# Folding a depthwise convolution into a projection, and moving normalisation work off VectorE

**Profiler page.** One profiled execution on the slowest core, in us unless ns is written; L12 is line 12 of the kernel. 1 busy time (PEld: TensorE's weight loads), 2 busy tenths in 40 slices (PEclk: granted clock), 3 DMA queues, 4 the chain that ended last, 5 costly groups with the idle time before them and its releaser, 6 DMA issues. The chain is left out here.

```text
span 6484.6 us, 101048 instructions
## 1 busy us (share of the span) xinstructions
PE 4991.9 (77%) x30082; PEld 2824.9 (44%) x30082; DVE 4759.5 (73%) x8618; ACT 3670.3 (57%) x5729; POOL 2283.8 (35%) x1375
## 2 busy tenths in 40 slices
PE   8978888878888788888888885777677767777666
PEld 2335555555555555555555551333333333333332
DVE  2037777667777677776776764989999999999997
ACT  4546666656666566665666663555555555555554
POOL 0011111111111111111111114666666666666665
PEclk9889999999999999999999996888888888888888
DMA  9953333323333333333333321332332223323332
GB/s 106 109 60 48 46 45 45 46 42 45 45 46 47 46 45 45 45 45 46 45 45 45 45 38 56 103 103 97 102 100 100 97 97 101 105 97 100 107 103 86
DMA packets 355010, 449.16 MB, mean 69 GB/s; under 512 B 45079, under 2 KB 288704, under 8 KB 354848
## 3 DMA queue, kind: packets, MB, share of 16 engines
q1 hardware_dynamic: 354848, 447.41, 36.2%
HBM read 282.94 MB, written 9.38 MB: 45 GB/s over the span
## 5 line engine op out<-in xcount | busy, mean ns | idle before, releaser
L1136 POOL TENSOR_TENSOR arena<-arena 128x916 f32<-128x916 f32 x512 | 1126.2, 2203 | 761.9 <-DVE arena L1470 584.7
L1374 ACT ACTIVATE ps<-arena 128x456 f32<-128x456 f32 x1024 | 650.1, 641 | 1085.1 <-DVE arena L1470 1083.7
L727 ACT ACTIVATE arena<-ps 128x788 f32<-128x788 f32 (+1 forms) x1024 | 843.0, 823 | 681.6 <-PE ps L650 680.9
L1470 DVE TENSOR_TENSOR_SCAN arena<-ps,arena 128x458 f32<-128x458 f32 x1024 | 1077.8, 1093 | 84.4 <-issue 40.9
L823 DVE TENSOR_REDUCE arena<-ps 128x4 f32<-128x788 f32 (+1 forms) x1024 | 991.8, 969 | 193.9 <-PE ps L631 193.4
L524 POOL TENSOR_SCALAR arena<-arena 128x788 bf16<-128x788 f32 x128 | 109.3, 854 | 2769.6 <-ACT arena L715 2769.6
L650 PE MATMUL ps<-arena 128*128 128x197 bf16 (+1 forms) x4096 | 800.4, 250 | 1.9 <-issue 1.9
L648 PE MATMUL ps<-arena 96*128 96x197 bf16 (+1 forms) x4096 | 798.8, 250 | 0.9 <-ACT arena L727 0.8
L1248 PE MATMUL ps<-arena 128*128 128x458 bf16 x1024 | 297.6, 373 | 427.0 <-DVE arena L1478 427.0
L1478 DVE TENSOR_TENSOR arena<-arena,ps 128x916 f32<-128x916 f32 x512 | 555.6, 1085 | 53.2 <-PE ps L1248 52.3
L631 PE MATMUL ps<-arena 96*128 96x197 bf16 (+1 forms) x4096 | 530.3, 252 | 81.5 <-DVE arena L823 62.5
(11 more groups left out here) (195 smaller groups left out, 8955.4 us busy)
## 6 DMA issues: line engine op xcount, KB each, us to landing
arena<-brows SPq DMA_DIRECT2D x512, 458.0 KB, 3.8
arena<-arena SPq DMA_DIRECT2D x1536, 98.5 KB, 4.2
arena<-in_x SPq DMA_DIRECT2D x192, 196.0 KB, 19.5
out<-arena SPq DMA_DIRECT2D x32, 128.0 KB
out<-arena SPq DMA_DIRECT2D x32, 101.0 KB
brows<-arena SPq DMA_DIRECT2D x32, 57.2 KB, 1.8
arena<-in_txt SPq DMA_DIRECT2D x32, 32.0 KB, 3.3
arena<-in_L_tok_qkv_w SPq DMA_DIRECT2D x4, 192.0 KB
```

Source lines behind the costliest of these rows:

```text
L727: sc.activation(probs[0:KT[t], ap, t].rearrange("p (a b) n -> p a (b n)", a=2), ps[0:KT[t], 2:4, 0:2 * NT], ACT.Exp).then_inc(sems["a_exp" ...
L1136: pool.tensor_tensor(flat(inp[:, n % 2]), flat(du[:, par]), flat(brep[:, n % RING]), ALU.mult).then_inc(sems["m_inp"], 1)
L1374: sc.activation(images(ps[:, k, 0:S2])[:, :, 1:S], images(delta[:, par, k])[:, :, 1:S], ACT.Exp, scale=amat[:, n:n + 1]).then_inc(sems["m_ ...
L1470: dve.tensor_tensor_scan(state[:, n % 2, k], ps[:, k, 0:S2], inp[:, n % 2, k], 0.0, ALU.mult, ALU.add).then_inc(sems["m_scan"], 1)
```

**Starting point.**

| | before |
|---|---|
| time, median of 3 | 6484.45 us (6475.12 to 6489.14) |
| the profiled execution's own time | 6486.4 us |
| its span in the profile | 6484.6 us |
| DVE busy | 4759.5 us (73%) |
| PE busy (weight loads apart) | 4991.9 us (77%) |
| ACT busy | 3670.3 us (57%) |
| POOL busy | 2283.8 us (35%) |

**Computes.**

```python
h = concatenate([layernorm(h, norm_w, norm_b), txt], axis=1)
h = h + attn(_layernorm(h))          # _layernorm: no weights
h = h + ffn(_layernorm(h))
# attn(x):
skip = x
xn = (x - mean(x)) * rsqrt(var(x) + EPS) * ln_g + ln_b     # the inner normalisation
xin, z = split(xn @ W_proj, 2)
# direction(u), for xin and for xin flipped in time:
u = softplus(causal_dwconv(u, conv_w, conv_b))             # 4 taps per channel
dt, B, C = split(u @ W_x);  delta = softplus(dt @ W_dt + b_dt)
state = exp(delta * A) * state + delta * B * u             # 16 states per channel
y = sum_n state * C + u * D
return (x1 + x2) * silu(z) + skip
# ffn(x): gelu(x W1^T + b1) W2^T + b2, W1 and W2 triangular
```

**Patch.** The four taps of the convolution no longer run on DVE. For each tap a weight matrix (the projection scaled by that tap, `wck`) is made once ahead of the stage, and PE adds up four shifted matmuls per direction in PSUM, with one small matmul that corrects the first three columns for the bias; ACT evicts straight into the convolution's result. The projection becomes `xz0`, `xz1` (the two directions) and `xz2` (the gate). The inner normalisation's own mean and variance matmuls go: its variance is worked out on ACT from that of the normalisation ahead of it. The residual `k_res` goes from DVE to POOL. The output norm's bias add goes from DVE to ACT (`n_bias`), its mean matmul goes. The residual of the gate is no longer added on DVE: PE adds it up in PSUM, in `f_center` and once more in `f_2`. `BETWEEN` is laid out anew. The core of the diff:

```diff
-        NORMS = ("n_center", "n_var", "n_norm", "txt", "k_center", "k_var", "k_norm", "g_center", "g_var", "g_norm")
-        INNER = ("xz", "conv0", "conv1", "conv2", "conv3", "su1", "su2", "su_err", "su3", "dbc", "dt", "split0", "split1",
+        s_w3, s_set, s_set2, s_mm3, s_ev3, s_neg, s_zero3, s_tap = (sem(n_) for n_ in "s_w3 s_set s_set2 s_mm3 s_ev3 s_neg s_zero3 s_tap".split())
+
+        NORMS = ("n_sq", "n_var", "n_norm", "n_bias", "txt", "k_center", "k_var", "k_norm", "k_yn")
+        INNER = ("xz0", "xz1", "xz2", "su1", "su2", "su_err", "su3", "dbc", "dt", "split0", "split1",
                  "split2", "split3", "sd1", "sd2", "sd_err", "sd3", "du", "z1", "z2", "z_arg", "z3", "z_gate")
         POST = ("gate", "f_center", "f_var", "f_norm", "f_1", "f_2", "f_add", "f_T")
-        BETWEEN = (("xz",), ("conv0", "conv1"), ("gate", "conv2", "conv3"), ("f_center", "su1"), ("f_var", "su2"),
-                   ("f_norm", "su_err"), ("f_1", "su3", "z1"), ("dbc", "z2"), ("dt", "n_center", "split0"),
-                   ("n_var", "f_2", "sd1", "split1"), ("f_add", "n_norm", "txt", "sd2", "split2", "z_arg"),
-                   ("f_T", "k_center", "sd_err", "split3"), ("k_var", "sd3"), ("k_norm", "du"), ("g_center", "z3"),
-                   ("g_var", "z_gate", "g_norm"))
+        BETWEEN = (("xz0", "xz1"), ("xz2", "su1"), ("gate", "su2"), ("f_center", "su_err"), ("f_var", "su3"),
+                   ("f_norm", "dbc"), ("f_1", "z1", "split0"), ("dt", "z2", "split1"), ("n_sq", "sd1", "split2"),
+                   ("n_var", "f_2", "sd2", "split3"), ("f_add", "n_norm", "n_bias", "txt", "sd_err", "z_arg"),
+                   ("f_T", "k_center", "sd3"), ("k_var", "du"), ("k_norm", "z3"), ("k_yn",), ("z_gate",))
...
+                    if name == "k_norm":
+                        done(pool, "k_normed", u)
+                        passed(pool)
+                        pool.tensor_tensor(images(hu(u), NT), images(hc)[:, :, 0:NT], images(skip)[:, :, 0:NT], ALU.add)
+                        pool.tensor_tensor(tu(u), images(hc)[:, :, NT:S], images(skip)[:, :, NT:S], ALU.add).then_inc(sems["k_res"], 1)
+                    elif name in ("su1", "sd1"):
...
-                    if name == "n_center":
-
-                        done(pe, "f_gelu", shift(u, -3))
-                        done(pe, "xz_out", shift(u, -1))
-                        center_of(hu(u), "n")
-                    elif name == "n_var":
+                    if name == "n_var":
                         done(pe, "dt_out", shift(u, -1), 1)
                         var_of(T2, "n", u)
                     elif name == "txt":
                         pe.wait_ge(s_txt[par], VD(u, 1))
-                        done(pe, "n_logged", u)
+                        done(pe, "n_scaled", u)
                         pe.transpose(ps[:, 7, 0:P], txt_rows[:, par, :], ident[:, :]).then_inc(sems["n_txt"], 1)
                     elif name == "k_center":
+                        done(pe, "f_gelu", shift(u, -3))
+                        done(pe, "xz_out", shift(u, -1), 0)
                         done(pe, "n_normed", u)
                         done(pe, "n_txt_out", u)
-                        center_of(hc, "k")
+                        pe.matmul(ps[:, 6, 0:S2], center[:, :], hc, start=True, stop=True).then_inc(sems["k_centered"], 1)
                     elif name == "k_var":
                         var_of(S2, "k", u)
-                    elif name == "g_center":
-                        done(pe, "k_normed", u)
-                        center_of(skip, "g")
-                    elif name == "g_var":
-                        var_of(S2, "g", u)
-                    elif name == "xz":
+                    elif name in ("xz0", "xz1"):
+                        j = int(name[2])
                         done(pe, "g_normed", u)
-                        for k in range(2):
-                            last = pe.matmul(ps[:, 6 + k, 0:S2], wp_f[:, k * D:(k + 1) * D], yn, start=True, stop=True)
-                        last.then_inc(sems["xz_mm"], 1)
+                        for k in range(TAPS):
+                            src = yn[:, :, k:k + S] if j == 0 else yn[:, ::-1, 2 * PADW - k:2 * PADW - k + S][:, :, ::-1]
+                            pe.matmul(ps[:, 6 + j, 0:S2], wck[:, k], src, start=(k == 0), stop=False)
+                        pe.matmul(images(ps[:, 6 + j, 0:S2])[:, :, 0:TAPS - 1], ident[:, :], edge, start=False, stop=True).then_inc(sems["xz_mm"], 1)
+                    elif name == "xz2":
+                        done(pe, "f_rows", shift(u, -3))
+                        pe.matmul(ps[:, 5, 0:S2], wp_f[:, D:2 * D], yn[:, :, PADW:PADW + S], start=True, stop=True).then_inc(sems["xz_mm"], 1)
...
                     elif name == "f_center":
-                        done(pe, "f_added", u)
+                        done(pe, "f_gated", u)
+                        done(pe, "k_res", u)

                         if not isinstance(u[0], int) or u[0] < PAIRS - 1:
-                            done(pe, "xz_out", shift(u, 2))
-                        done(pe, "f_rows", shift(u, -1))
-                        center_of(h1, "f")
+                            done(pe, "xz_out", shift(u, 2), 1)
+                        pe.matmul(ps[:, 6, 0:S2], center[:, :], h1, start=True, stop=False)
+                        o = images(ps[:, 6, 0:S2])
+                        pe.matmul(o[:, :, 0:NT], center[:, :], images(hu(u), NT), start=False, stop=False)
+                        pe.matmul(o[:, :, NT:S], center[:, :], tu(u), start=False, stop=True).then_inc(sems["f_centered"], 1)
                     elif name == "f_var":
                         var_of(S2, "f", u)
                     elif name == "f_1":
                         done(pe, "f_normed", u)
-                        pe.matmul(ps[:, 6, 0:S2], w1T, yn, start=True, stop=True).then_inc(sems["f_mm1"], 1)
+                        pe.matmul(ps[:, 6, 0:S2], w1T, ynf, start=True, stop=True).then_inc(sems["f_mm1"], 1)
                     elif name == "f_2":
                         done(pe, "f_gelu", u)
                         if not isinstance(u[0], int) or u[0] < PAIRS - 1:
                             done(pe, "dt_out", shift(u, 2), 1)
-                        pe.matmul(ps[:, 5, 0:S2], w2T, gl, start=True, stop=True).then_inc(sems["f_mm2"], 1)
+                        o = images(ps[:, 5, 0:S2])
+                        pe.matmul(ps[:, 5, 0:S2], w2T, gl, start=True, stop=False)
+                        pe.matmul(ps[:, 5, 0:S2], ident[:, :], h1, start=False, stop=False)
+                        pe.matmul(o[:, :, 0:NT], ident[:, :], images(hu(u), NT), start=False, stop=False)
+                        pe.matmul(o[:, :, NT:S], ident[:, :], tu(u), start=False, stop=True).then_inc(sems["f_mm2"], 1)
...
-                    if name in ("n_center", "k_center", "g_center", "f_center"):
-                        squared(T2 if name[0] == "n" else S2, name[0], u)
-                    elif name in ("n_var", "k_var", "g_var", "f_var"):
-                        rstd(T2 if name[0] == "n" else S2, name[0], u)
-                    elif name == "xz":
-                        done(sc, "xz_mm", u)
-                        done(sc, "conv_step", shift(u, -2), 2 * TAPS - 1)
+                    if name == "n_sq":
+                        sc.activation(sq3[:, 0:T2], hu(u), ACT.Square).then_inc(sems["n_squared"], 1)
+                    elif name in ("k_center", "f_center"):
+                        squared(S2, name[0], u)
+                    elif name == "f_var":
+                        rstd(S2, "f", u)
+                    elif name == "n_var":
+                        v = ps[:, 7, 0:T2]
+                        done(sc, "n_vared", u)
+                        sc.activation(v, v, ACT.Ln, bias=eps_col[:, :]).then_inc(sems["n_logged"], 1)
+                        done(sc, "n_logged", u)
+                        sc.activation(v, v, ACT.Exp, scale=-0.5).then_inc(sems["n_rstd"], 1)
+                    elif name == "n_bias":
+                        done(sc, "n_scaled", u)
+                        sc.activation(images(hc)[:, :, 0:NT], images(hc)[:, :, 0:NT], ACT.Identity,
+                                      bias=mvec[:, NB:NB + 1]).then_inc(sems["n_normed"], 1)
+                    elif name == "k_var":
+                        v = ps[:, 7, 0:S2]
+                        done(sc, "k_vared", u)
+                        sc.activation(v, v, ACT.Ln, bias=eps_col[:, :]).then_inc(sems["k_logged"], 1)
+                        done(sc, "k_logged", u)
+                        sc.activation(rs3, v, ACT.Exp, scale=-0.5).then_inc(sems["k_rstd"], 1)
+                        done(sc, "k_rstd", u)
+                        sc.activation(v, v, ACT.Exp, scale=-1.0).then_inc(sems["g_powed"], 1)
+                    elif name == "k_norm":
+                        v = ps[:, 7, 0:S2]
+                        done(sc, "g_powed", u)
```

(113 more changed lines are left out.)

15 lines of the change are left out of this document (6 added, 9 removed).

**After the run.**

| | before | after |
|---|---|---|
| time, median of 4 | 6485.14 us (6475.12 to 6489.14) | 6590.41 us (6579.88 to 6595.71) |
| the profiled execution's own time | 6486.4 us | 6594.96 us |
| its span in the profile | 6484.6 us | 6593.2 us |
| DVE busy | 4759.5 us | 4507.1 us |
| PE busy (weight loads apart) | 4991.9 us | 5169.0 us |

The account below looks back on a forecast made before the run. DVE was taken to bound the scan stage: of some 12 us a unit leaving it, 3 to 5 us return as stalls, so 32 x 8.3 = 265 us less gives 6220 us, 6110 to 6330 us in 8 of 10 cases.

Parts of the forecast that it names:

- DVE sets the pace, and some 12 us a unit leave it: Scan stage: DVE, busy 368 of 400 us, is the limit; work leaving it is on the path, 380 us at most.
- 10.9 us a unit counted from the rows: DVE between scans: taps, two residual adds and bias add leave, 223 us over 20.5 units; gate's residual adds about 1 us more.
- The stalls behind the other engines, put at 3 to 5 us a unit: Scan stage: chains of other engines that DVE's work had hidden now stall it, leaving about 8 of the 12 us gained.
- 8.3 us less: Each of 32 units in the scan stage: net gain after stalls, 265 us in all.
- the wait for the text copy's transpose: Scan stage: the text copy now waits for a transpose that follows the scaling; counted within 3 to 5 us of stalls.
- the place of the taps: PE, step 0: tap matmuls stand ahead of the spread C the next product needs, at up to 0.47 us each.
- That only PE's falling clock could make it slower: PE becomes the limit, tap matmuls take twice as long: 13 us stall a unit, not 4; about 6520 us; slower 0.04.
- POOL takes its residual without setting the pace: Scan stage: POOL, at 65%, takes an added 1.5 us a unit and does not become the limit.

**Why the prediction was wrong.**

The forecast was 6220 us, 265 us faster; measured was 6590.4 us, 105 us slower. The main cause: PE reaches the matmuls that spread C over the partitions late at three places in every unit, and VectorE (DVE), the engine that sets the pace, waits for them 365 us over the span where it had waited 52. Loosening a single wait on PE, with every matmul kept, brought the changed kernel to 6445.6 us, below the kernel before; taking the three causes away together (with three of the four taps left out) brought it to 6289.7 us.

- **DVE sets the pace, and some 12 us a unit leave it: half right.** The operations are gone, about 380 us by their rows. But DVE's busy time fell by 252 us only. A part of those rows was waiting for POOL: in the steady part of the stage the residual adds took 1.61 and 2.14 us and the bias add 1.51 us, at the start of the stage, where POOL is idle, 0.57, 0.22 and 0.43 us. With these and the first tap (1.02 against 0.50 us) about 5 of the 10.9 us a unit counted from the rows were waiting, an estimate. After the change such waiting shows in others: the softplus steps and the gate's argument, which now stand elsewhere in the order, grew by 108 us over the span; no run tested what their place costs. Busy time of an engine that can be locked out by another can't simply be taken away.
- **The stalls behind the other engines, put at 3 to 5 us a unit: this is the step that failed.** Over 1600 us of the stage DVE's idle time rose from 6.7 to 18.4 us a unit, by 11.6 us, and its busy time fell from 71.3 to 63.7 us, by 7.6 us: a unit became 4.0 us longer where 8.3 us less had been forecast. Of the idle time 11.9 us are waits for the spread C (1.6 before) and 4.9 us waits for POOL's inputs (none to speak of before); the wait for the text copy's transpose, which the forecast named too, is 0.5 us. Two errors made the waits for C. First, the place of the taps was named, but the matmuls were priced at 0.47 us, 0.93 us for two; two records are one fp32 matmul, and such pairs start 0.77 us apart at the full clock. The eight taps and their edges take 7.05 us where "over 3 us" had been written, and the product that follows waits 4.5 us; with one tap in place of four that wait went and the kernel took 6456.9 us. Second, the forecast named nothing of what else the new order of the chains puts ahead of the spread C. The matmuls of `dbc` (they make dt, B and C) were moved into the step of the feed-forward's normalisation and wait 5.0 us for it: loosening that wait gave 145 us. And behind the gate the convolution no longer covers the two matmuls that add u * D, a further wait of 3.6 us.
- **That only PE's falling clock could make it slower: too narrow.** The forecast named as its strongest rival that PE becomes the limit, the taps taking twice as long at a fallen clock, with 13 us of stalls a unit and 6520 us, and gave a slower kernel a chance of 4%. The size came close partly by luck: the taps did take twice what had been written, but the four of the second direction started 0.79 us apart at a granted clock of 1.00, so it was the price that was half. The clock is a part: filling PE's wait for the gate with three useless matmuls a unit kept it up and gave 59 us alone. `dbc` too ran at a granted clock of 0.50 behind its wait (3.39 us, and 1.77 us with the wait loosened); what the clock costs there was not measured apart. But the kernel before had the same low clock behind the gate, and there the convolution covered it.
- **POOL takes its residual without setting the pace: right, but not the whole of it.** With these adds back on DVE the kernel took 6595.1 us, the same. Still DVE's scans wait for POOL's inputs 144.5 us where they had waited 1.4, because POOL waits for the DMA that replicates B (443.9 us, 160.1 before), which its queue issues behind the stores and the spill of B. That was not in the sum. The wait behind the spill hung on the late `dbc`: with its wait loosened it was 4.45 us in place of 8.61. The one behind the stores stayed at 7.93 us, and that the queue's order is its reason was read from the trace only.

The account of the span: 252 us less busy DVE (with the 108 us that came back in it), 313 us more waiting for the spread C and 143 us more for POOL's inputs make +204 us. Three waits of before shrank by 97 us together: those for the softplus correction on POOL (38.3 to 6.8 us), for the roots on ACT ahead of the inner and the feed-forward normalisation (41.9 to 7.3 us), and those at the scan that no engine ended (40.9 to 10.4 us). That leaves +107 us, and the two profiled executions differ by 109 us; the other waits changed by 16 us or less each and nearly cancel.

**What to carry to other kernels.**

Work taken off the engine that sets the pace also covered other engines' chains; before counting it as a gain, walk through the new order step by step and ask of each engine what stands ahead of the next operation that the pacing engine needs. Price a matmul by the distance between starts of whole matmuls, and check by the counts how many records one has. When a wait stands in an in-order queue, ask which reader really has to be done: one wait made less strict gave 145 us here, more than the 105 us that the whole change cost.

**What the runs showed of the hardware.**

- An fp32 matmul of 458 columns takes 0.77 us at 2.4 GHz (granted clock 1.00) and 1.53 us at 1.2 GHz (0.50), in two records; two bf16 matmuls take 0.39 us, 0.20 us each. The Trainium skill, page "FP8 and Floating Point Precision", section "TensorE Precision Notes", says that true FP32 needs four passes through the array; 0.77 against 0.20 us agrees.
- Three more matmuls a unit made the kernel 59 us faster. Behind an idle time of 2.48 us PE's next two matmuls took 1.40 and 1.53 us, the second at a granted clock of 0.50, and with the idle time filled 0.88 and 0.77 us at 1.00.
- A VectorE operation with two operands in SBUF stood still until POOL's operation was over: 2.40 us beside it, 1.10 us without, and the waiting is counted as busy. An addition with one tensor operand in SBUF was slower too: 1.51 us on average in the steady part of the stage, where POOL works, and 0.43 us at its start, where POOL is idle.
